# A two-layer graph kernel: a separate stream of A for the node support, the edge cell moved into its own chunk, one product for three heads, and the chunk loop written out

## The chip, the cores and the metric

The kernel runs on one core of a Trainium2 chip. The metric is the device time of one execution in microseconds (us); three runs of the kernel before gave 1378.48 to 1380.12 us, median 1379.7 us.

## The reference, cut to what matters

There are 4096 nodes of 128 features, and a dense 4096 x 4096 matrix `adj` in float32 (non-negative here, with a full diagonal). Everything is in float32.

```python
h = relu(layernorm(x));  x = x + relu(adj @ (h @ W) + b)        # the layer
h = relu(layernorm(x))
A = adj - diag(adj)                                             # no diagonal
node_support = A @ h
edge_output = gru(node_support, h, edge weights)                # the edge cell
for k in range(3):                                              # the heads
    hW = h @ gat_W[k]
    e+ , e- = leaky_relu of (A > 0) @ hW and (A < 0) @ hW, times gat_a[k]
    att = softmax over j of (e+[j] where A > 0, e-[j] where A < 0)
    edge_support += (att * A) @ hW / 3
node_output = gru(edge_support, h, node weights)                # the node cell
out = x + diag * edge_output + diag * node_output
```

`gru` has two gates (sigmoid, computed as tanh of the half), a candidate (tanh) and the mixture of candidate and h.

## The kernel before, in words

`adj` is read transposed, in 8 chunks of 512 destination columns and 32 tiles of 128 source rows (256 tiles in all). A matmul here is float32, 128 x 128 weights against 512 columns, and stands in the trace as two records, since TensorE takes float32 in two passes. The engines run in this order:

- **Layer** (0 to 266 us). TensorE multiplies each tile (`products`, L452), ScalarE takes signs (L656), VectorE packs them as one byte per edge (L862) into `big`. A comes through `ring1`, 4 slots of 2 tiles (512 KB each). After the last tile of a chunk come `apply_w0` (L468), `residual` and `normalise` on VectorE, `transpose_h` (L475) and `project` (L481). For the last chunk nothing is left to run beside them.
- **Masks** (281 to 353 us). Two passes of `mask_products` (L518), 32 turns each. VectorE makes a mask per turn (L947) and reduces the turn's sums (L970); between the passes it works out window weights (L1033 to L1004).
- **Heads** (368 to 1354 us). Per chunk c and tile `it`: VectorE writes three arguments (L1177), ScalarE takes three exponentials (L764), VectorE multiplies each with the tile of A (L1190) into `wgt`, a ring of 4 tiles, and TensorE multiplies the three with h (L560, banks 0 to 2). TensorE also multiplies the same tile of A itself with h: `a4_support` (L548, bank 3), the node support. These read A from `a4`, 4 slots of 4 tiles (1 MB), loaded by SyncE (L383) once TensorE has finished with a slot (`tile_done`). GpSimd multiplies the diagonal block out of every slot first (`clean`, L1345), and both TensorE and VectorE wait for that (`a4_clean`). In chunk 0 the support runs 9 tiles ahead of the heads (`AHEAD`): 6 + 3 of them stand ahead of the first heads tile, on both sides of `spread_guards` (L568).
- **Cells.** Both cells of chunk c are worked out in chunk c + 1 (`after`, L602 on TensorE, with its counterparts on the other engines), the last chunk's after all tiles: 24.2 us in which only the cells run. Their TensorE part is 3 matmuls each for `hidden` (L600), 3 for `gatw` (L610), 3 with the support (L615, L619), 3 with the heads' sum (L626, L628), and 4 small transposes (L633): 15 matmuls.

Chunk 0 is written out; chunks 1 to 7 are one loop in every engine's program (`Fori`). At tile 15 of chunk 0 SyncE stores the guards and denominators as rows, waits until they are in memory, and loads them back broadcast over the partitions (L407 to L415, `load_rows` L401).

The order of the work around the change is written by hand in each engine's program. What waits for what near the heads:

```python
pe.wait_ge(a4_clean, c * NG + (g + 1))             # L545: support, each 4th tile
pe.wait_ge(w_ready, c * (NT * HEADS) + (6 + it * HEADS + k + 1))   # L557: each head
dve.wait_ge(tile_done, c * NT + (it + 1))          # L1187: slot of wgt free
sp.wait_ge(tile_done, c * NT + (4 + GRP * (g + 1)))   # L434: slot of a4 free
```

## Time and profile before

| | us |
|---|---|
| median of 3 runs | 1379.7 |
| profiled execution | 1379.85 |
| its span (first to last instruction) | 1378.0 |
| TensorE busy (share of the span) | 1309.7 (95%) |
| VectorE busy | 1179.0 (86%) |
| ScalarE busy | 695.4 (50%) |
| GpSimd busy | 144.2 (10%) |
| TensorE in the chain that ended last | 75% of the span |
| VectorE in the chain that ended last | 15% of the span |
| read from HBM | 155.74 MB |
| mean granted clock of TensorE | 0.969 of full |

The profile is of one execution. "Busy" is the time in which an engine had an instruction under way, so two overlapping instructions count once, while the mean duration of a group counts each in full. The profiled execution took 1.85 us more than its span.

### The profile page before, as it was taken

What the parts mean: (1) busy time and instruction counts of PE and PEld (TensorE: products, weight loads), DVE (VectorE), ACT (ScalarE), POOL (GpSimd) and SP (SyncE); (2) the same over time, 40 slices, a digit from 0 to 9 for tenths busy, and PEclk for the clock granted to TensorE, in tenths of its full rate; (3) what the DMA queues carried; (4) which work ended last, traced back from release to release, by engine and by line L of the source; (5) the groups of instructions that cost most, each with busy time, mean ns of one, the idle gap of its engine ahead of it and who ended that gap; (6) DMA issues with size and microseconds to landing.
All of it is one profiled execution on the core that took longest, in us unless ns stands there. A gap on an engine that the chain in (4) does not pass through costs nothing.

```text
span 1378.0 us, 18673 instructions
## 1 busy us (share of the span) xinstructions
PE 1309.7 (95%) x5060; PEld 615.0 (45%) x5060; DVE 1179.0 (86%) x2407; ACT 695.4 (50%) x1026; POOL 144.2 (10%) x96
## 2 busy tenths in 40 slices
PE   5999999786897999999999999999999999999997
PEld 2444444386543444444444444444444444444443
DVE  6677767789798979997997999799979979997994
ACT  5665655400355545555555455455545545554561
POOL 0000000002014111111111111111011101111100
PEclk9999999957998999999999999999999999999998
DMA  8798889513014311421331133113123211421100
GB/s 261 237 303 298 304 297 301 198 38 123 1 65 129 108 61 62 138 84 61 107 114 62 61 107 115 56 68 128 62 76 122 84 61 61 135 86 61 61 23 8
DMA packets 53017, 162.87 MB, mean 118 GB/s; under 512 B 4752, under 2 KB 18512, under 8 KB 44752
## 3 DMA queue, kind: packets, MB, share of 16 engines
q1 hardware_dynamic: 46416, 155.85, 33.6%
q10 hardware_dynamic: 6528, 6.29, 1.3%
q14 instruction: 58, 0.48, 0.1%
q8 instruction: 15, 0.25, 0.1%
HBM read 155.74 MB, written 6.39 MB: 118 GB/s over the span
## 4 chain that ended last, share of the span: by engine, by line
PE 75%; DVE 15%; issue 4%; DMA 3%; ACT 2%; POOL 1%; DVEq 0%; ACTq 0%; POOLq 0%; SPq 0%
PE bank L560 40%; PE bank L548 12%; PE bank L461 10%; PE bank L518 4%; DVE big L1177 4%; DVE big L1190 3%; PE bank L600 3%; DMA ring<-in_adjT 3%; PE bank L610 1%; PE bank L615 1%; POOL big L1345 1%; ACT sgn L656 1%; PE bank L626 1%; DVE big L862 1%; ACT S L690 1%
## 5 line engine op out<-in xcount | busy, mean ns | idle before, releaser
L560 PE MATMUL bank<-big,h 128*128 128x512 f32 x1536 | 705.8, 596 | 6.7 <-DVE big L1190 6.7
L764 ACT ACTIVATE big<-big,vecs 128x512 f32<-128x512 f32 x768 | 499.5, 713 | 353.1 <-DVE big L1177 353.1
L1190 DVE TENSOR_TENSOR big<-big 128x512 f32<-128x512 f32 x768 | 481.8, 680 | 7.6 <-PE bank L560 7.3
L560 PEld LDWEIGHTS bank<-big,h 128*128 128x128 f32 x1536 | 291.5, 191 | 383.6 <-issue 307.9
L1177 DVE TENSOR_SCALAR big<-big,vecs 128x512 f32 (+1 forms) x768 | 381.6, 552 | 9.7 <-issue 9.2
L548 PE MATMUL bank<-big,h 128*128 128x512 f32 x512 | 261.5, 595 | 9.0 <-POOL big L1345 8.2
L461 PE MATMUL bank<-ring,S 128*128 128x512 f32 x512 | 232.4, 607 | 17.9 <-DVE S L857 9.4
L1345 POOL TENSOR_TENSOR big<-big,small 128x512 f32<-128x512 f32 x64 | 112.1, 1752 | 622.4 <-DMA big<-in_adjT 622.4
L656 ACT ACTIVATE sgn<-ring 128x1024 bf16<-128x1024 f32 x128 | 132.2, 1053 | 70.1 <-DMA ring<-in_adjT 56.0
L461 PEld LDWEIGHTS bank<-ring,S 128*128 128x128 f32 x512 | 95.6, 193 | 137.8 <-issue 106.7
L548 PEld LDWEIGHTS bank<-big,h 128*128 128x128 f32 x512 | 97.0, 191 | 128.2 <-issue 118.2
L862 DVE TENSOR_SCALAR big<-sgn 128x1024 uint8<-128x1024 bf16 x128 | 88.4, 691 | 64.8 <-ACT sgn L656 63.6
L1207 DVE TENSOR_SCALAR ring<-bank,small 128x512 f32<-128x512 f32 x15 | 11.3, 751 | 75.2 <-PE bank L619 75.2
L867 DVE TENSOR_TENSOR wsum<-wsum,big 128x256 uint32<-128x256 uint32 x128 | 54.5, 426 | 4.4
L947 DVE TENSOR_SCALAR S<-big 128x1024 uint32 (+1 forms) x64 | 47.2, 742 | 4.0 <-issue 3.3
L600 PE MATMUL bank<-S,sgn 128*128 128x512 f32 x96 | 43.8, 592 | 0.0
L518 PE MATMUL bank<-ring,S 128*128 128x54 bf16 x1024 | 31.0, 191 | 12.3 <-DVE ring L1004 12.1
L782 ACT ACTIVATE S<-bank,small 128x512 f32<-128x512 f32 x15 | 10.3, 687 | 56.8 <-PE bank L615 31.3
L518 PEld LDWEIGHTS bank<-ring,S 128*128 128x128 fp8e4 x1024 | 30.4, 99 | 12.9 <-issue 12.6
L1355 POOL TENSOR_TENSOR ring<-S,ring 128x512 f32<-128x512 f32 x14 | 18.7, 1333 | 156.8 <-ACT ring L788 156.8
L518 PE MATMUL bank<-mvU,S 128*128 128x21 bf16 x1024 | 28.3, 180 | 3.0 <-DVE mvU L1004 3.0
L518 PEld LDWEIGHTS bank<-mvU,S 128*128 128x128 fp8e4 x1024 | 28.0, 104 | 3.4 <-issue 3.1
(161 smaller groups left out, 420.3 us busy)
## 6 DMA issues: line engine op xcount, KB each, us to landing
ring<-in_adjT SPq DMA_DIRECT2D x128, 512.0 KB, 4.8
big<-in_adjT SPq DMA_DIRECT2D x64, 1024.0 KB, 4.8
big<-rden_scratch SPq DMA_DIRECT2D x8, 768.0 KB, 9.5
big<-guard_scratch SPq DMA_DIRECT2D x7, 768.0 KB, 7.4
xr<-in_x SPq DMA_DIRECT2D x8, 256.0 KB, 5.9
x_scratch<-xr ACTq DMA_DIRECT2D x8, 256.0 KB, 5.4
hT_scratch<-gT ACTq DMA_DIRECT2D x8, 256.0 KB, 4.1
S<-hT_scratch SPq DMA_DIRECT2D x8, 256.0 KB, 2.7
```

Source lines behind the costliest of these rows:

```text
L461: last = nc.tensor.matmul(bank[OUT[jc % 2]][:, :], S[:, it, :], ring1[:, g % RING1, r, :], start=(it == 0), stop=(it == NT - 1))
L518: last = nc.tensor.matmul(bank[b][:, 0:cols], masks[:, b * sides + s, it, :], moving[:, s, it, :], start=(s == 0 and it == 0), stop=(s == ...
L548: nc.tensor.matmul(bank[3][:, :], h[:, it, :], a4[:, g % RING, r, :], start=(it == 0), stop=(it == NT - 1))
L560: last = nc.tensor.matmul(bank[k][:, :], h[:, it, :], wgt[:, it % RING, k, :], start=(it == 0), stop=(it == NT - 1))
L600: nc.tensor.matmul(bank[b][:, :], whh[:, cell, gate, :], hTc, start=True, stop=(gate == 2))
L656: nc.scalar.activation(sgn[:, g % 2, :], ring1[:, g % RING1, :, :], ACT.Sign).then_inc(a1_used_act, 1)
L764: nc.scalar.activation(expo[:, it % 2, k, :], args[:, it % 2, k, :], ACT.Exp, bias=scores[:, it, k:k + 1]).then_inc(e_ready, 1)
L862: nc.vector.tensor_scalar(codes8[:, jc * QT:(jc + 1) * QT, g * GRP1:(g + 1) * GRP1, :].rearrange("p n t j -> p t n j"), sgn[:, g % 2, :].r ...
L867: own.step(nc.vector.tensor_tensor(any_bits, any_bits, code32[:, jc * QT:(jc + 1) * QT, g * GRP1:(g + 1) * GRP1, :], ALU.bitwise_or), wait ...
L1177: nc.vector.tensor_scalar(arg, row, caps[:, it, k:k + 1], None, ALU.min).then_inc(arg4_ready, 1)
L1190: nc.vector.tensor_tensor(wgt[:, it % RING, k, :], expo[:, it % 2, k, :], a4[:, (it // GRP) % RING, it % GRP, :], ALU.mult)\
L1345: nc.gpsimd.tensor_tensor(blocks, blocks, m[:, None, :].to_broadcast([P, GRP, P]), ALU.mult).then_inc(a4_clean, 1)
```

## The change

- **Support.** `a4_support` goes. The 256 support matmuls (`support`, numbered s) take A a second time, through `ring1` and a stream of its own of 128 loads of 512 KB (`load_s`); within a chunk they begin with the tile behind the diagonal blocks, which come last and are the only ones cleaned (`clean_support`). FILL = 44 of them are put at fixed places ahead of the first heads tile: 2 ahead of the last `apply_w0`, 8 ahead of its `transpose_h`, 2 ahead of `project`, 4 ahead of the first mask pass, 16 between the passes, 6 + 6 around `spread_guards`. The other 212 stand ahead of the heads tiles by `plan`, evenly up to tile 236 (`SUP_END`), 2 per tile at most, and none for 3 tiles after a chunk's sum is complete. After each chunk's last one TensorE waits for its own matmul before it signals `sup_done`.
- **Heads.** The three products of a tile become one instruction over 3 x 512 columns, with A's tile broadcast, and one semaphore step. TensorE waits once per tile. A slot of `a4` is loaded again when VectorE's product is done. Only the slot that holds the diagonal is cleaned (8 of 64), and only VectorE waits for that.
- **Cells.** The edge cell of chunk c is worked out in chunk c (tiles 20 to 28); the node cell in chunk c + 1 at tiles 1 to 19. The last node cell is written out on its own: `hidden` ahead of the last tile, each head's sum taken as soon as it is ready, and the last additions arranged so that fewer wait for the candidate.
- **Other.** All 8 chunks are written out. The four small VectorE steps at L1151 to L1155 move into the masks. Weights of the cells are loaded after the masks (they lie in the new buffer `work` with the masks' scratch); the bias is loaded at the start. `sup`, `caps` and `offI` get buffers of their own.

```diff
+SUP_END = 236
+def support_plan():
+    plan, done, s, pause = [], {}, FILL, 0
+    for T in range(NS):
+        want = min(NS, FILL + -(-(T + 1) * (NS - FILL) // SUP_END))
+        first = s
+        while s < want and T >= pause and s - first < 2:
+            s += 1
+            if s % NT == 0:
+                done[T] = s // NT - 1
+                pause = T + 3
+                break
+        plan.append(range(first, s))
...
             for T in range(NS):
...
+                if it % GRP == 0 and n < NC * NG:
+                    sp.wait_ge(w_ready, 2 + T + GRP)
+                    load4(n // NG, n % NG)
+                for s in plan[T]:
+                    G = s // GRP1 + RING1
+                    if s % GRP1 == GRP1 - 1 and G < NC * NG1:
+                        sp.wait_ge(s_used, G - RING1 + 1)
+                        load_s(G)
...
+            def support(numbers):
+                for s in numbers:
+                    G, it = s // GRP1, support_tile(s)
+                    if s % GRP1 == 0:
+                        pe.wait_ge(a1_in[G % RING1], 16 * (NC * NG1 // RING1) + 16 * (G // RING1 + 1))
+                        if s % NT >= NT - QT:
+                            pe.wait_ge(s_clean, s // NT * (QT // GRP1) + (s % NT - (NT - QT)) // GRP1 + 1)
+                    if s % NT == 0 and s > 0:
+                        pe.wait_ge(sup_taken, s // NT)
+                    last = nc.tensor.matmul(bank[SUP][:, :], h[:, it, :], ring1[:, G % RING1, s % GRP1, :],
+                                            start=(s % NT == 0), stop=(s % NT == NT - 1))
...
+                    if s % NT == NT - 1:
+                        pe.wait_ge(s_used, (s + 1) // GRP1)
+                        pe.sem_inc(sup_done, 1)
...
-            def tile(c, it):
...
-                for k in range(HEADS):
-                    pe.wait_ge(w_ready, c * (NT * HEADS) + (6 + it * HEADS + k + 1))
+            def heads(T):
+                c, it = T // NT, T % NT
+                pe.wait_ge(w_ready, 2 + T + 1)
+                for k in range(HEADS):
...
+            def weights(T):
+                dve.wait_ge(e_ready, 2 * HEADS + (T + 1) * HEADS)
+                dve.wait_ge(tile_done, T + 1)
...
+                nc.vector.tensor_tensor(wgt[:, T % RING, :, :], expo[:, T % 2, :, :],
+                                        edges[:, None, :].to_broadcast([P, HEADS, CH]), ALU.mult).then_inc(w_ready, 1)
...
-            with pe.Fori(1, NC) as c:
-                after(c, "start")
-                for it in range(NT):
-                    tile(c, it)
-                    after(c, it)
-            for it in ["start", *range(NT)]:
-                after(NC, it, last_chunk=True)
+            for T in range(NS):
+                c, it = T // NT, T % NT
+                if it == 0 and c > 0:
+                    pe.wait_ge(cand_ready, 2 * c - 1)
+                    hidden(1, c - 1)
+                support(plan[T])
...
+                heads(T)
...
+                after(T)
+                if T == NS - 2:
+                    pe.wait_ge(cand_ready, 2 * NC - 1)
+                    hidden(1, NC - 1).then_inc(hid_done, 1)
+            node_sum(NC - 1)
+            pe.wait_ge(es_ready, NC)
...
```

Three places show what moves. The first is TensorE's queue after the layer's last tile of A. Before:

```order
L461 MATMUL bank<-ring,S 128x512 x8
L468 MATMUL bank<-w,zT 128x128 x4
L475 MATMUL bank<-ident,h 128x128 x4
L481 MATMUL bank<-V,gT 128x6 x4
L524 TENSOR_LOAD tops
```

With the change, where L530 is `support`:

```order
L497 MATMUL bank<-ring,S 128x512 x8
L530 MATMUL bank<-ring,h 128x512 x2
L504 MATMUL bank<-w,work 128x128 x4
L530 MATMUL bank<-ring,h 128x512 x8
L511 MATMUL bank<-ident,h 128x128 x4
L530 MATMUL bank<-ring,h 128x512 x2
L517 MATMUL bank<-V,work 128x6 x4
L530 MATMUL bank<-ring,h 128x512 x4
L586 TENSOR_LOAD tops
```

16 support matmuls now stand in four places where the queue had none.

The second is TensorE's end. Before, all of this stood behind the last heads tile:

```order
L600 MATMUL bank<-S,sgn 128x512 x3
L610 MATMUL bank<-S,zT 128x512 x3
L615 MATMUL bank<-S,gT 128x512 x2
L619 MATMUL bank<-S,gT 128x512
L600 MATMUL bank<-S,sgn 128x512 x3
L626 MATMUL bank<-S,gT 128x512 x2
L628 MATMUL bank<-S,gT 128x512
L633 MATMUL bank<-ident,big 128x128 x4
```

With the change (L612 is a heads matmul, L653 `hidden`, L664 and L666 the edge cell's inputs, L659 `node_sum`):

```order
L653 MATMUL bank<-S,work 128x512 x3
L612 MATMUL bank<-big,h 128x512 x3
L664 MATMUL bank<-sup,work 128x512 x2
L666 MATMUL bank<-sup,work 128x512
L612 MATMUL bank<-big,h 128x512 x27
L653 MATMUL bank<-S,work 128x512 x3
L612 MATMUL bank<-big,h 128x512 x3
L659 MATMUL bank<-S,wT 128x512 x3
L711 MATMUL bank<-S,work 128x512
L712 MATMUL bank<-S,work 128x512
L713 MATMUL bank<-S,work 128x512
L671 MATMUL bank<-ident,big 128x128 x4
```

Nine of the 15 matmuls now stand ahead of the last heads matmul, six and the transposes behind it.

The third is VectorE in the heads, one tile with its waits. Before:

```order
L1177 TENSOR_SCALAR big<-big,vecs 128x512 [waits e_ready] x3
L1185 REGISTER_ALU
L1187 REGISTER_ALU [waits e_ready]
L1190 TENSOR_TENSOR big<-big 128x512 [waits tile_done]
L1185 REGISTER_ALU
L1190 TENSOR_TENSOR big<-big 128x512 [waits e_ready]
L1185 REGISTER_ALU
L1190 TENSOR_TENSOR big<-big 128x512 [waits e_ready]
```

With the change, two tiles, the second of which starts a new slot of A, and the output of a chunk between them:

```order
L1267 TENSOR_SCALAR big<-big,caps 128x512 [waits e_ready] x3
L1275 TENSOR_TENSOR big<-big 128x1536 [waits tile_done,e_ready]
L1300 SCALAR_TENSOR_TENSOR big<-bank4,small,big 128x128 [waits out_stored,x1c_in,yT_done]
L1300 SCALAR_TENSOR_TENSOR big<-bank4,small,big 128x128 x3
L1267 TENSOR_SCALAR big<-big,caps 128x512 [waits e_ready] x3
L1275 TENSOR_TENSOR big<-big 128x1536 [waits a4_in1,tile_done,e_ready]
```

The three products are one, and it waits for A's load itself where it waited for GpSimd's cleaning.

## Rows read from the trace of the kernel before

**Rows 1.** Windows of the three stages: us, engines' busy time (instructions), granted clock, DMA share, GB/s:

```profile
0.00:266.00 266.00, 246.03 (x664) 113.71 (x664) 189.59 (x510) 153.41 (x184) 0.99 (x7) 0.99 0.86 284
266.00:368.50 102.50, 75.29 (x2095) 66.72 (x2094) 84.37 (x224) 7.82 (x14) 8.84 (x8) 0.73 0.16 57
368.50:1353.80 985.30, 974.14 (x2268) 428.35 (x2269) 892.95 (x1655) 529.03 (x822) 134.40 (x81) 0.99 0.24 82
```

**Rows 2.** Groups by line and form: count, busy us, mean ns, idle before:

```profile
L560 PE MATMUL bank<-big,h 128*128 128x512 f32 x1536 | 705.8, 596 | 6.7 <-DVE big L1190 6.7
L1190 DVE TENSOR_TENSOR big<-big 128x512 f32<-128x512 f32 x768 | 481.8, 680 | 7.6 <-PE bank L560 7.3 <-ACT big L764 0.3
...
L1345 POOL TENSOR_TENSOR big<-big,small 128x512 f32<-128x512 f32 x64 | 112.1, 1752 | 622.4 <-DMA big<-in_adjT 622.4
...
L1084 DVE TENSOR_TENSOR ring<-ring 128x576 f32<-128x576 f32 x1 | 0.8, 759 | 0.0
```

**Rows 3.** Timeline of TensorE, one chunk: start us, us, what, count, idle before:

```profile
658.88 2.84 PE L560 MATMUL bank<-big,h 128*128 128x512 f32 x6 [0.18 <-DVE big L1190]
...
680.44 1.02 PE L548 MATMUL bank<-big,h 128*128 128x512 f32 x2
...
683.87 1.02 PE L548 MATMUL bank<-big,h 128*128 128x512 f32 x2
...
783.16 2.41 PE L560 MATMUL bank<-big,h 128*128 128x512 f32 x5 [0.18 <-DVE big L1190]
```

**Rows 4.** Windows between layer and heads (clock is the column after POOL):

```profile
270.00:274.00 4.00, 0.00 (x0) 0.00 (x0) 3.44 (x20) 0.20 (x1) 0.00 (x0) 0.72 0.17 66
281.00:300.00 19.00, 19.00 (x691) 18.77 (x692) 17.22 (x44) 0.00 (x0) 0.00 (x0) 0.50 0.11 32
321.00:325.00 4.00, 3.66 (x82) 3.69 (x83) 3.23 (x13) 0.00 (x0) 0.52 (x1) 0.50 0.03 8
```

**Rows 5.** Timeline of TensorE from the layer's end to the first mask pass:

```profile
267.11 1.16 PE L468 MATMUL bank<-w,zT 128*128 128x128 f32 x8 [0.68 <-ACT zT L662]
274.24 1.12 PE L475 MATMUL bank<-ident,h 128*128 128x128 f32 x4 [5.97 <-DVE h L892]
276.03 1.88 PE L481 MATMUL bank<-V,gT 128*128 128x6 f32 x8 [0.67 <-ACT gT L675]
280.94 28.34 PE L518 MATMUL bank<-mvU,S 128*128 128x21 bf16 x1024 [3.03 <-DVE mvU L1004]
```

**Rows 6.** Timeline of the second mask pass: TensorE, and VectorE's first sum:

```profile
321.34 31.24 PE L518 MATMUL bank<-ring,S 128*128 128x54 bf16 x1024 [12.07 <-DVE ring L1004]
...
324.38 0.21 DVE L970 TENSOR_REDUCE wsum<-bank 128x54 f32 x1
```

**Rows 7.** Timeline ahead of the first heads tile:

```profile
361.18 3.60 PE L548 MATMUL bank<-big,h 128*128 128x512 f32 x8
...
365.41 2.46 DVE L1177 TENSOR_SCALAR big<-big,vecs 128x512 f32<-128x512 f32 x6 [3.70 <-issue]
...
368.53 5.49 PE L560 MATMUL bank<-big,h 128*128 128x512 f32 x6 [3.75 <-DVE big L1190]
```

**Rows 8.** Timeline around tile 20 of chunk 0:

```profile
431.01 13.34 POOL L1345 TENSOR_TENSOR big<-big,small 128x512 f32<-128x512 f32 x1 [12.65 <-DMA big<-in_adjT]
...
444.40 2.08 PE L548 MATMUL bank<-big,h 128*128 128x512 f32 x2 [8.23 <-POOL big L1345]
446.27 4.22 PE L560 MATMUL bank<-big,h 128*128 128x512 f32 x6
```

**Rows 9.** Timeline of the end, from the last heads matmul on:

```profile
1353.84 2.74 PE L600 MATMUL bank<-S,sgn 128*128 128x512 f32 x6
1354.04 1.89 DVE L1198 TENSOR_TENSOR S<-bank,big 128x512 f32<-128x512 f32 x3 [8.47 <-PE bank L560]
...
1366.06 0.69 ACT L782 ACTIVATE big<-bank,small 128x512 f32<-128x512 f32 x1 [1.34 <-PE bank L626]
...
1375.30 0.39 ACTq L792 DMA_DIRECT2D out<-ring  x1
```

681 lines of the change are left out of this document (360 added, 321 removed).

## The prediction

> **What bounds the kernel now.** I read the windows of the stages first [rows 1]. In the heads (368.5 to 1353.8 us) TensorE is busy 974.1 of 985.3 us, VectorE 893.0, ScalarE 529.0, and DMA has a share of 0.24 at 82 GB/s. The groups by line [rows 2] say what TensorE does there; its mean of 596 ns is of one of two overlapped records, so I take the price of a matmul from start to start in the timeline of one chunk [rows 3]: a tile of four matmuls takes 683.87 - 680.44 = 3.43 us, 0.858 us each. A chunk takes 783.16 - 658.88 = 124.3 us; its 128 + 15 matmuls account for 122.7. The other 1.6 us are transposes, the loop's edge and short waits for VectorE. So in this stage a matmul taken out of TensorE's queue is worth 0.858 us, unless VectorE takes over. Outside it TensorE is not the bound: between 266 and 368.5 us it is busy for 75.3 of 102.5 us, at a mean clock of 0.73 [rows 1], waiting for VectorE's chain. That is where the change puts work.
>
> **The change, part by part.** The sum is against the profiled execution's 1379.85 us (1378.0 of span and 1.85 around it), which is 0.15 above the median of the runs.
>
> *Support moved out of the heads.* Of 256 support matmuls 9 stand ahead of the heads today and 44 after the change: 35 x 0.858 = **-30.0**.
>
> *Cells moved into them.* The last chunk's edge cell (6 matmuls) and the node cell's `hidden` (3) now stand ahead of the last heads matmul: 9 x 0.858 = **+7.7**.
>
> *The gap after the layer.* TensorE sat idle 0.68, 5.97, 0.67 and 3.03 us there [rows 5], 10.4 in all; 2 + 8 + 2 + 4 supports take 13.7 at full clock. Not all of the excess of 3.4 is delay, since the clock, 0.72 on average in 270 to 274 us and half (1.2 GHz) after it [rows 4, 5], now has no idle time in which to fall: L475 and L481 took 1.12 and 1.88 us at half clock and give back about 1.4, and part of what is left falls into waits for copies. Between 0 and 3.4 I take +0.9.
>
> *The gap between the mask passes.* It was 12.07 us [rows 6]. 16 supports take 13.7 us at full clock. The row of 281 to 300 us [rows 4] shows a granted clock of 0.50 (1.2 GHz) with TensorE busy for all of its 19 us, and the second pass, 12 us of idle time later, still began at 0.50; so I don't expect the first pass to keep or raise the clock, and the supports would start at half clock. What that costs I read from the two restarts at half clock in the heads: six records took 5.49 us instead of 2.74 [rows 7], and eight took 6.3 instead of 3.8 [rows 8]. With 2.6 added it is 16.3 us, and the second pass starts 0.9 + 4.2 = 5.1 us later, near 326.4. Its first sum stood at 324.38, 3.0 after TensorE's start, while a turn takes 31.24 / 32 = 0.98 [rows 6]: about 2 us of that delay are free, and the first sum comes at 327.4. The four small steps now ahead of it (0.8 in all) fit into this. From there the pass runs as before: +3.1 in all, with -0.5 to +7 as ends (full clock and no excess; a late load of A or late cleaning of the diagonal on top).
> The Trainium skill (TensorE: Matmul & The Clock Gate, Why this matters for your kernels) says that a TensorE without long idle gaps keeps its high clock. By it the queue, now without a gap from the layer on, would run at full clock here and the sum would be 2.6 us lower; the row of the first pass speaks against it, as there the engine was busy throughout at half clock.
>
> *First heads tile.* From the second pass on, the chain is VectorE's: small steps, then 3.70 us of its own issue time, arguments at 365.41, heads at 368.53 [rows 7]. Four small steps leave it (-0.8), and the first matmul now waits for three exponentials and the whole product instead of one of each (+1.1): +0.3. Together **+3.4** ahead of the heads. Meanwhile TensorE had 12 matmuls and then 3.75 us idle [rows 7]; with 16 the idle time is near 1.7. An idle of 0.68 left the clock up [rows 5] and one of 3.75 brought it down to half. 1.7 is nearer the former: the half-clock start goes, 5.49 - 2.74 = **-2.7** (0 if it stays).
>
> *The stall in chunk 0.* TensorE sat 8.23 us for GpSimd, whose cleaning took 13.34 us where the group's mean is 1.75 [rows 2, 8], in a stretch in which VectorE ran without a pause; then it ran at half clock: 2.08 + 4.22 instead of 1.02 + 2.74, 2.5 more. Now neither the heads' nor chunk 0's support wait for a cleaning there, and what is still cleaned is asked for 6 to 8 tiles (over 20 us) ahead: **-10.7**. What is late next is SyncE, which stands still while the rows are stored; 8 supports and 12 tiles of A are loaded by then, some 30 us.
> The Trainium skill (SBUF — State Buffer, Who interferes with whom) has the two engines lock each other out of a shared port, for a whole instruction, when VectorE reads two inputs from SBUF and GpSimd reads too. That is what the 13.34 us look like, and by it the longer fused product locks for longer at a time; the cover above is larger than that.
>
> *Loop and drains.* Without the loop's edge TensorE saves about 0.2 us in each of 7 turns: **-1.3**. Seven times it waits for its own matmul before `sup_done`: the end's signal takes 0.2 (L1198 starts 0.20 after L600 does [rows 9]), and loading the next weights as much: 7 x 0.4 = **+2.8** (0 to 5).
>
> *The fused product.* Three products take 481.8 / 256 = 1.88 us of VectorE's time per tile. No row has one of 1536 columns; between 512 and 576 columns the time grows from 680 to 759 ns [rows 2], which scaled up gives 1.94, and 1.6 would be without any fixed part. I take 1.75. VectorE's load in the heads falls from 893 to about 860 us, with GpSimd's 56 cleanings fewer to collide with. It is not on TensorE's path: **0**, as long as the ring of four tiles keeps TensorE fed. The SyncE queue has 128 loads more; 212 x 0.262 = 55.6 MB fall into the heads, which raises 82 GB/s to about 143, half of the 284 that the layer shows [rows 1]: 0.
>
> *The end.* From the last heads matmul (1353.84) to the end it is 1378.0 - 1353.84 = 24.2 us [rows 9]. Now: the last head's sum (0.9 with its signal), one matmul and a copy (1.8), one matmul and a tanh (1.8; ScalarE's took 0.69 [rows 9]), the second gate behind it (0.9 more before the candidate can be taken), tanh (0.8), two products on VectorE (1.5; the other three are done beside ScalarE), transposes and output (2.5), and the store, which took 2.7 from its issue at 1375.30. With signals of 0.2 at the eight changes of engine it is 14.7: **-9.5** (-7 to -11).
>
> The sum: -30.0 + 7.7 + 3.4 - 2.7 - 10.7 - 1.3 + 2.8 - 9.5 = -40.3. 1379.85 - 40.3 = 1339.6; I say **1340**.
>
> **The rivals.**
> (a) *VectorE or ScalarE loses its lead.* Gates are now waited for by ScalarE two tiles behind TensorE's matmuls instead of three, `take_support` stands in between, and in the last 20 tiles TensorE needs 3 x 0.858 = 2.6 us per tile and VectorE 2.46 / 2 for the arguments [rows 7] and 1.75 for the product, 3.0. For it: the 0.18 us waits for VectorE already in the chunk [rows 3]. Against: some 90 us less work than TensorE over the stage. It would cost 1 to 3 us a chunk: +8 to +24, about 1352.
> (b) *The stall stays in another form*: SyncE in its wait for the rows, or the cleaning of the diagonal, holds the support's ring back. +10.7: 1350.
> (c) *Full clock between the passes*, as the page on TensorE would have it: -2.6, 1337.
> (d) *The gaps take nothing*: every support put there delays the chain by its own time, as TensorE would be the bound there too. 35 matmuls give back 30.0: 1370. Against it: 27 us of idle time [rows 1].
> (e) *Slower: VectorE becomes the bound through the fused product.* If the broadcast operand makes it slow, VectorE's stage is 893 + 256 x (p - 1.88) for a product of p us. It overtakes the whole gain when the stage is over 992 us, at p = 2.27; at 2.5 it is 1052, which with the 372 ahead, the end of 14.7 and 1.85 gives 1440. Against it: L1084 with 576 columns costs no more per column than L1190.
> (f) *DMA.* The Trainium skill (SBUF — State Buffer, A bandwidth-pool intuition that's wrong) calls HBM almost always the bottleneck of the whole. If the added 55.6 MB came on top at 284 GB/s they would cost 196 us: 1536. The share of 0.24 speaks against it [rows 1].
>
> **How the numbers follow.** The forecast has 0.55, (a) 0.20, (b) 0.10, (c) 0.10, (d) 0.03, (e) and (f) 0.01 each. The forecast's own ends, with its terms' bounds, are 1333 and 1347; with (c), (b) and most of (a) the range is 1331 to 1356. All but (e), (f) are faster by more than 0.2% (2.8 us, about what a measurement of this kernel can tell from no change): 0.97 faster, 0.01 the same, 0.02 slower.
>
> **What would show it.** The first heads matmul near 372 us at full clock; no idle time of TensorE over 1 us near tile 20; chunks of 119 to 121 us; the fused product between 1.6 and 1.9 us; 14 to 16 us from the last heads matmul to the end. Chunks over 122 us with TensorE waiting for VectorE would speak for (a), a hole after the row stores for (b), a second pass that starts before 325 us for (c) and one after 330 us, with the heads as late, for a part of (d). I am wrong if the time is above 1356.

## Result and profile after

The changed kernel takes **1362.9 us** (median of 4 runs, 1360.2 to 1366.0) against 1379.7: ratio 0.987, 95% interval 0.985 to 0.989. It is faster, as forecast, but by 17 us (1.3%) instead of 40, and 7 us above the range. Its profiled execution took 1363.3 us with a span of 1361.5.

Windows of the changed kernel at its own three stages (layer, masks, heads), columns as in [rows 1]:

```profile
0.00:270.60 270.60, 245.58 (x664) 113.61 (x665) 189.93 (x511) 152.99 (x184) 1.28 (x8) 0.99 0.86 283
270.60:385.70 115.10, 104.56 (x2166) 78.47 (x2164) 85.13 (x223) 9.67 (x16) 4.13 (x5) 0.85 0.47 160
385.70:1346.20 960.50, 950.75 (x2217) 417.69 (x2218) 838.22 (x1151) 529.15 (x822) 67.38 (x43) 1.00 0.41 140
```

The heads last 24.8 us less, but they begin 17.2 us later, where I had said 3.4 (4.3 of the 17.2 are the scatter of the layer, see experiment 1). Groups by line, beside [rows 2]:

```profile
L612 PE MATMUL bank<-big,h 128*128 128x512 f32 x1536 | 701.7, 596 | 12.7 <-DVE big L1275 11.3 <-PE bank L530 0.5
...
L1275 DVE TENSOR_TENSOR big<-big 128x1536 f32<-128x1536 f32 x256 | 447.6, 1749 | 23.3 <-ACT big L838 23.2
```

The fused product takes 1.75 us, as taken. TensorE waits 11.3 us for VectorE in the heads now, where it was 6.7. Timeline of TensorE in the changed kernel from the last support ahead of the first mask pass (L580 is `mask_products`, L530 the support) to the first heads tile (L612), beside [rows 5 to 7]:

```profile
283.05 3.68 PE L530 MATMUL bank<-ring,h 128*128 128x512 f32 x8
286.57 0.20 PE L580 MATMUL bank<-mvU,S 128*128 128x21 bf16 x2
288.16 3.38 PE L580 MATMUL bank<-mvU,S 128*128 128x21 bf16 x125 [1.39 <-issue]
292.73 0.20 PE L580 MATMUL bank<-mvU,S 128*128 128x21 bf16 x1 [1.20 <-issue]
293.34 26.36 PE L580 MATMUL bank<-mvU,S 128*128 128x21 bf16 x896 [0.41 <-DVE vecs L1054]
319.56 11.36 PE L530 MATMUL bank<-ring,h 128*128 128x512 f32 x24
331.80 3.67 PE L530 MATMUL bank<-ring,h 128*128 128x512 f32 x8 [0.89 <-POOL ring L1429]
336.35 2.40 PE L580 MATMUL bank<-work,S 128*128 128x54 bf16 x83 [0.88 <-DVE S L1031]
340.46 27.72 PE L580 MATMUL bank<-work,S 128*128 128x54 bf16 x941 [1.71 <-issue]
...
385.70 4.51 PE L612 MATMUL bank<-big,h 128*128 128x512 f32 x6 [2.90 <-DVE big L1275]
```

Two things stand there that I had not put into the sum: pauses that the trace calls "issue", in which TensorE waits for no engine, inside the mask passes; and a half-clock start of the heads, which was to go. VectorE ahead of the heads, in the changed kernel:

```profile
372.94 1.90 DVE L1184 TENSOR_TENSOR S<-ident,vecs 128x512 f32<-128x512 f32 x3
381.21 2.46 DVE L1267 TENSOR_SCALAR big<-big,caps 128x512 f32<-128x512 f32 x6 [6.38 <-issue]
```

Its own "issue" pause is 6.38 us, against 3.70 [rows 7].

The stages side by side, from the start times of TensorE's records in each trace (a "loss" is the sum of what start-to-start distances in the heads exceed the usual 0.429 us of a record, where one exceeds it; the "pauses" are the sum of the start-to-start distances over 0.15 us in the first mask pass, where 0.03 is usual):

| us | before | after | difference | forecast |
|---|---|---|---|---|
| layer ends | 266.3 | 270.6 | +4.3 | 0 |
| gap ahead of pass 1 | 14.7 | 16.0 | +1.3 | +0.9 |
| pass 1 (pauses in it) | 28.2 (0.5) | 33.0 (5.5) | +4.8 | 0 |
| gap ahead of pass 2 | 12.2 | 16.8 | +4.6 | +4.2 |
| pass 2 | 31.1 | 31.6 | +0.5 | -2.0 |
| gap ahead of the heads | 16.1 | 17.7 | +1.6 | +0.3 |
| heads (losses in them) | 985.3 (21.5) | 960.5 (19.0) | -24.8 | -34.2 |
| end | 24.2 | 15.3 | -8.9 | -9.5 |

### The profile page after: what moved, and what is told of

The parts are those of the page before. It is cut to its first block, busy times and chain, and to the rows that moved or that the text cites. A ratio compares the mean times of both kernels' runs of the same rounds, so it can differ in the third digit from the quotient of the medians.

```text
span 1361.5 us, 14925 instructions
## 1 busy us (share of the span) xinstructions
PE 1307.5 (96%) x5060; PEld 612.4 (45%) x5060; DVE 1119.6 (82%) x1895; ACT 694.5 (51%) x1026; POOL 72.8 (5%) x56
## 4 chain that ended last, share of the span: by engine, by line
PE 73%; DVE 13%; issue 7%; DMA 3%; ACT 3%; POOL 0%; DVEq 0%; ACTq 0%; POOLq 0%; SPq 0%
PE bank L612 39%; PE bank L530 12%; PE bank L497 8%; PE bank L580 4%; DVE big L1275 3%; DMA ring<-in_adjT 3%; DVE big L1267 3%; PE bank L653 3%; PE bank L664 2%; PE bank L659 2%; ACT work L723 1%; DVE big L946 1%; PE bank L666 1%; ACT big L838 1%; ACT S L757 1%
## 5 line engine op out<-in xcount | busy, mean ns | idle before, releaser
L612 PE MATMUL bank<-big,h 128*128 128x512 f32 x1536 | 701.7, 596 | 12.7 <-DVE big L1275 11.3
L1275 DVE TENSOR_TENSOR big<-big 128x1536 f32<-128x1536 f32 x256 | 447.6, 1749 | 23.3 <-ACT big L838 23.2
L612 PEld LDWEIGHTS bank<-big,h 128*128 128x128 f32 x1536 | 290.9, 191 | 389.1 <-issue 361.3
L1267 DVE TENSOR_SCALAR big<-big,caps 128x512 f32<-128x512 f32 x768 | 355.5, 516 | 6.9 <-issue 6.4
L530 PE MATMUL bank<-ring,h 128*128 128x512 f32 x512 | 254.9, 594 | 1.5 <-POOL ring L1429 0.9
L723 ACT ACTIVATE work<-ring 128x1024 bf16<-128x1024 f32 x128 | 131.8, 1053 | 71.3 <-DMA ring<-in_adjT 51.5
L530 PEld LDWEIGHTS bank<-ring,h 128*128 128x128 f32 x512 | 96.7, 191 | 119.7 <-issue 118.8
L946 DVE TENSOR_SCALAR big<-work 128x1024 uint8<-128x1024 bf16 x128 | 88.4, 690 | 68.9 <-ACT work L723 67.7
L1454 POOL TENSOR_TENSOR big<-S,big 128x512 f32<-128x512 f32 x15 | 21.1, 1405 | 466.2 <-ACT big L851 466.2
L653 PE MATMUL bank<-S,work 128*128 128x512 f32 x96 | 43.8, 592 | 0.0
L1429 POOL TENSOR_TENSOR ring<-ring,offI 128x256 f32<-128x256 f32 x16 | 27.1, 1696 | 308.2 <-DMA ring<-in_adjT 308.2
L580 PE MATMUL bank<-mvU,S 128*128 128x21 bf16 x1024 | 29.6, 179 | 3.5 <-issue 2.6
L580 PE MATMUL bank<-work,S 128*128 128x54 bf16 x1024 | 30.1, 190 | 2.6 <-issue 1.7
L580 PEld LDWEIGHTS bank<-work,S 128*128 128x128 fp8e4 x1024 | 29.7, 98 | 3.8 <-issue 3.5
L580 PEld LDWEIGHTS bank<-mvU,S 128*128 128x128 fp8e4 x1024 | 28.5, 103 | 5.2 <-issue 4.9
```

Source lines behind the costliest of these rows:

```text
L530: last = nc.tensor.matmul(bank[SUP][:, :], h[:, it, :], ring1[:, G % RING1, s % GRP1, :], start=(s % NT == 0), stop=(s % NT == NT - 1))
L580: last = nc.tensor.matmul(bank[MASK_BANKS[b]][:, 0:cols], masks[:, b * sides + s, it, :], moving[:, s, it, :], start=(s == 0 and it == 0), ...
L612: last = nc.tensor.matmul(bank[k][:, :], h[:, it, :], wgt[:, T % RING, k, :], start=(it == 0), stop=(it == NT - 1))
L653: last = nc.tensor.matmul(bank[b][:, :], whh[:, cell, gate, :], hTc[c % 2], start=True, stop=(gate == 2))
L723: nc.scalar.activation(sgn[:, g % 2, :], ring1[:, g % RING1, :, :], ACT.Sign).then_inc(a1_used_act, 1)
L946: nc.vector.tensor_scalar(codes8[:, jc * QT:(jc + 1) * QT, g * GRP1:(g + 1) * GRP1, :].rearrange("p n t j -> p t n j"), sgn[:, g % 2, :].r ...
```

## Experiments

From `quiet_gap` to `three_products` each is the changed kernel with the edit shown; ratios are to the kernel before on the same chip, whose median there was 1379.7 to 1383.4 us. So a difference in us between two of the runs is good to some 3 to 4 us, and the ratios are the better guide. Where a text says "the change", the changed kernel is meant.

### 1. The kernel before, once more

> The kernel before, once more, for the stage that neither theory explains: the layer, whose last matmul ended at 265.4 us in the profile of before and 270.6 us in that of the changed kernel, though its instructions are the same up to the last chunk. If that is chance of the single execution, this run can end the layer anywhere from 265 to 271 us; if it lies with the changed program (where its buffers or its code are), this run ends it at 265 to 266 again and all variants of the changed kernel at 269 or later.

1382.7 us (one run). Its layer ends at 270.3 us, in the profile shown before at 266.3; over all profiles taken, of both kernels and of the edits, it ends between 265.2 and 270.7. So the +4.3 in the table's first row is within the scatter of single executions, as the kernel before shows it by itself, and I don't count it to the change. It also means that a profile's end is good to some 4 us only, while its stages can be compared.

### 2. What makes the pauses in the first pass

Three edits: the loads of the first 12 support tiles left out (`quiet_gap`: the support of the first chunk is then another), the fills ahead of pass 1 left to the heads (`no_gap1`), and those ahead of pass 2 (`no_gap2`).

```diff
# quiet_gap
-  sp.dma_start(ring1[:, G % RING1, :, :], aT_v[...]).then_inc(a1_in[G % RING1], 16)
+  if G < 12: sp.sem_inc(a1_in[G % RING1], 16)
+  else: sp.dma_start(ring1[:, G % RING1, :, :], aT_v[...]).then_inc(a1_in[G % RING1], 16)
# no_gap1
-FILL_Z, FILL_LN, FILL_T, FILL_U, FILL_E, FILL_G = 2, 8, 2, 4, 16, 12
+FILL_Z, FILL_LN, FILL_T, FILL_U, FILL_E, FILL_G = 0, 0, 0, 0, 16, 12
# no_gap2
+FILL_Z, FILL_LN, FILL_T, FILL_U, FILL_E, FILL_G = 2, 8, 2, 4, 0, 12
```

(With 28 fills instead of 44, the last two stop short of the first chunk's diagonal, so GpSimd's cleaning of it and `take_support(0)` move to their regular places in the heads.)

> The changed kernel without the first 12 loads of the support stream (the 24 first support matmuls take what lies in the ring, so the support of the first chunk is another). Theory A: TensorE's pauses with no releaser in the first mask pass (1.39, 1.20 and 0.41 us, pass 33.1 us against 28.5 before) come from the branch into the pass, whose instructions must come while the DMA queues are full of A (0.91 share before the pass, 0.17 in the kernel before). Then the pass is back to 28 to 29 us and the kernel at 1357 to 1359. Rival B: they come from the longer program itself, or from the supports in TensorE's queue, traffic or not; then the pass stays at 32 to 34 us and the kernel at 1361 to 1365. The pause of 1.71 us in the second pass has its traffic left and should stay under A too.

> The changed kernel without the 16 support matmuls ahead of the first mask pass; they are taken in the heads instead. Theory A: the heads grow by 16 x 0.858 = 13.7 us, the gap before the pass shrinks by 0 to 1, and the pass loses its pauses (4.6), if no loads run there: 13.7 - 5 = +8 to +9, 1371. Rival C: the supports in this gap took as much as they gave, as everything behind them came later: within 2 us of the changed kernel, 1361 to 1365.

> The changed kernel without the 16 support matmuls between the mask passes. The gap measured 16.8 us against 12.0 before, and the second pass began with a pause. Theory A: the heads grow by 13.7, the gap shrinks by 4.8 and the pause of 1.7 goes: +7, 1370. Rival C: within 2 us of the changed kernel, as the delay of the passes takes all of it.

Measured: `quiet_gap` 1358.7 us (0.983, 0.981 to 0.986), `no_gap1` 1374.7 (0.995, 0.993 to 0.996), `no_gap2` 1370.6 (0.993, 0.991 to 0.995). Both fills pay: without them the kernel is 11.8 and 7.7 us slower than with them. Rival (d), that the gaps take nothing, is out. (The sum of the losses in the heads hardly moves, 20.8 and 20.5 us for 19.0; where they lie does, see experiment 4.)

The pauses of pass 1 are 5.4 us in `no_gap2`, 2.7 in `quiet_gap` and 0.2 in `no_gap1`. Timeline of TensorE in `quiet_gap`:

```profile
286.67 3.35 PE L583 MATMUL bank<-mvU,S 128*128 128x21 bf16 x127
290.26 0.19 PE L583 MATMUL bank<-mvU,S 128*128 128x21 bf16 x1 [0.23 <-issue]
```

The pass takes 30.1 us, between the two lengths that I had set against each other. It helps to part the pauses: in the changed kernel 3.6 us of them lie in the pass's first 128 matmuls and 1.9 behind them, in `quiet_gap` 1.0 and 1.6. So most of the first part goes with the loads, and the rest stays. What `no_gap1` has besides is the 3 us in which TensorE stands ready for the pass and waits for VectorE. The next run gives it that wait and keeps the transfers: only the four supports right ahead of the pass go to the heads.

```diff
# idle_pass1
+FILL_Z, FILL_LN, FILL_T, FILL_U, FILL_E, FILL_G = 2, 8, 2, 0, 16, 12
```

> The changed kernel without the 4 support matmuls right ahead of the first mask pass (taken in the heads: +3.4 us), all loads left in. The quiet variant kept 2.7 of the 5.5 us that pauses take in the first pass, the variant without any supports there kept 0.2. Theory A1: the pauses need both, traffic and a TensorE that comes to the branch without having waited; with about 3 us of waiting left in front of the pass they fall under 1.5 us although the loads still run, and the kernel is within 2 us of the changed one. Rival A2: traffic alone makes them; then they stay at 4 to 5.5 us and the kernel is 3 us slower, 1366.

1355.3 us (0.981, 0.980 to 0.983), **7.5 us less** than the change. Timeline of TensorE in `idle_pass1`:

```profile
275.07 1.88 PE L530 MATMUL bank<-ring,h 128*128 128x512 f32 x4
276.79 0.95 PE L517 MATMUL bank<-V,work 128*128 128x6 f32 x8
280.58 28.71 PE L580 MATMUL bank<-mvU,S 128*128 128x21 bf16 x1024 [2.84 <-DVE mvU L1088]
309.14 15.09 PE L530 MATMUL bank<-ring,h 128*128 128x512 f32 x32
324.07 28.77 PE L580 MATMUL bank<-work,S 128*128 128x54 bf16 x1024
```

The pass runs through (its pauses are 0.8 us). What TensorE does ahead of it is a branch and a loop: it reads whether there are negative edges, and jumps to one of two versions of `mask_products`, whose turn is 128 matmuls long. In the changed kernel 2 matmuls ran, then came a pause, 125, a pause, and 1 (128 in all, the first turn); the other 896 have distances of 0.16 to 0.29 us at or just behind the edges of the turns, 1.9 in all, and no long one. Of the 4.8 us by which the pass is longer than before, 3.2 are lost in the first turn and 1.6 behind it. The DMA view of the changed kernel, in the windows 285.7 to 286.7 and 290.4 to 291.5 us, has one packet each of the instruction queue q8 (its columns: packets, MB, share):

```profile
q8 instruction: 1, 0.02, 6.0%
```
```profile
q8 instruction: 1, 0.02, 5.6%
```

and none in the two pauses behind them. So each pause ends 1.2 to 1.5 us after a packet of instructions has come. It is so for every pause of over 0.3 us in the first turn, in all the profiles that have one, but for the one of 0.61 behind the first turn's last matmul, which is in part a wait for VectorE (0.41 in the row of 293.34). In `quiet_gap` the first of the two packets comes 3.0 us ahead of the pass instead of 0.85, and the first pause is missing. I read it as TensorE's code that is fetched after the jump: a TensorE that comes early and waits for data hides it, one that comes with a full queue of work from the left doesn't. The packets aren't tied to an engine in the trace, so that link is an inference; that the wait ahead removes the pauses is measured. The change and the four edits in which TensorE goes straight from supports into the pass, with all loads, have 5.3 to 5.9 us of pauses; the profiles with 2.8 us or more of waiting ahead of the pass, those of the kernel before among them, have 0.2, 0.5, 0.5, 0.5, 0.6, 0.8, 1.3 and 2.3. So the wait takes most of it away, not always all.

The second pass shows that this is not the whole rule. Its long pauses (1.71 us in the changed kernel) end 1.4 to 1.6 us after such a packet too. But `idle_pass1`, `order_drain`, `end_246` and `weights_later` come to it with TensorE busy to the last and have none, while the changed kernel had waited 0.88 us, and in `no_gap1` a pause of 2.56 us stands ahead of it and a second one behind its 115th matmul:

```profile
328.24 3.27 PE L580 MATMUL bank<-work,S 128*128 128x54 bf16 x115 [2.56 <-issue]
334.96 27.66 PE L580 MATMUL bank<-work,S 128*128 128x54 bf16 x909 [3.45 <-issue]
```

What decides when the packet is asked for stays open.

Of the 7.5 us some are scatter of the layer: without that stage the two profiles differ by 4.7. The first pass is 4.5 us shorter in `idle_pass1`, the second 3.0 and the gap ahead of that 1.9; the heads, with four matmuls more, are 3.6 longer and the gap ahead of them 1.6.

### 3. The pause of VectorE ahead of the heads

`quiet_gap3` holds back the weights' loads and the six late support loads until the first arguments are written, and takes 8 instead of 12 supports into this gap.

```diff
+            sp.wait_ge(arg4_ready, 1)
             for dst, name in ((wih[:, 0], "edge_WihT"), ...
-FILL_Z, FILL_LN, FILL_T, FILL_U, FILL_E, FILL_G = 2, 8, 2, 4, 16, 12
+FILL_Z, FILL_LN, FILL_T, FILL_U, FILL_E, FILL_G = 2, 8, 2, 4, 16, 8
# and TensorE's wait for the weights from tile 0 to the first cell (diff in 6)
```

> The changed kernel with the cells' weights and the support loads from the 21st on held back until VectorE's first arguments are out, and 8 instead of 12 supports ahead of the heads. VectorE's issue time between its last guard product and those arguments was 5.4 us before (1.73 + 3.70) and 6.4, 8.9, 9.0 and 8.1 in the four profiles of the changed kernel and its variants. Theory A (VectorE's instructions at its branches wait behind the loads): it falls to 5 to 6 us, the gap between the second pass and the first heads tile to about 16; with 4 supports more in the heads (+3.4) the kernel is at 1362 to 1366. Rival B (it is the longer jump over the written-out program): it stays at 8 to 9 and the kernel at 1366 or more.

1368.6 us (0.991, 0.989 to 0.993): slower than the change by 5.7. Timelines of VectorE and TensorE in `quiet_gap3`:

```profile
376.16 2.47 DVE L1268 TENSOR_SCALAR big<-big,caps 128x512 f32<-128x512 f32 x6 [5.55 <-issue]
...
384.28 2.07 PE L531 MATMUL bank<-ring,h 128*128 128x512 f32 x2 [8.54 <-DMA ring<-in_adjT]
```

VectorE's pause is the shortest of all versions of the change (5.55 us, others 6.3 to 9.8), as theory A had it, but the edit made a hole of its own: the first support of the heads' queue was one of those held back, and TensorE stood 8.54 us for it, with the finished heads product behind it. The run says something of the pause and nothing of its price. `weights_later` in experiment 6 is without that hole.

### 4. Drains, and GpSimd's order

```diff
# order_drain, TensorE
-                    if s % NT == NT - 1:
-                        pe.wait_ge(s_used, (s + 1) // GRP1)
-                        pe.sem_inc(sup_done, 1)
# ScalarE
-                act.wait_ge(sup_done, c + 1)
+                act.wait_ge(s_used, (c + 1) * NT // GRP1)
# GpSimd
-                for s in plan[min(T + 6, NS - 1)] if T + 6 < NS else ():
+                for s in plan[min(T + 3, NS - 1)] if T + 3 < NS else ():
```

> The changed kernel with two waits taken out, at places far apart in the trace: ScalarE waits for TensorE's last support matmul by its own count (s_used) instead of TensorE waiting for itself, and GpSimd cleans the support's diagonal 3 instead of 6 tiles ahead. Drain: seven pauses of 0.39 us in the heads (at 460, 595, 729, 865, 1004, 1140 and 1272 us) vanish, -2.7. Order: at 966 to 972 us in chunk 4 VectorE waited 5.2 us for a difference that stood behind a cleaning which waited for its load, and TensorE lost 3.0 us and 1.6 at half clock. If the order in GpSimd's queue is the cause this goes, -4.6; if the load itself was late TensorE waits for it there instead. Both: 1355 to 1357; the losses in the heads, 22 us, fall to 15.

1354.4 us (0.980, 0.978 to 0.981), **8.5 us less** than the change. The run has two edits, and the trace tells them apart. The drain of the changed kernel at 595 us, in TensorE's timeline (1.18 us from the support's start to the next matmul, where two records take 0.86):

```profile
594.38 1.02 PE L530 MATMUL bank<-ring,h 128*128 128x512 f32 x2
595.56 4.96 PE L612 MATMUL bank<-big,h 128*128 128x512 f32 x11
```

and without it:

```profile
593.01 1.02 PE L530 MATMUL bank<-ring,h 128*128 128x512 f32 x2
593.86 6.60 PE L609 MATMUL bank<-big,h 128*128 128x512 f32 x15
```

Seven of these are 2.7 us. The larger part is one place in chunk 4 of the changed kernel:

```profile
970.03 0.73 POOL L1429 TENSOR_TENSOR ring<-ring,offI 128x256 f32<-128x256 f32 x1 [58.12 <-DMA ring<-in_adjT]
970.72 1.26 POOL L1454 TENSOR_TENSOR big<-S,big 128x512 f32<-128x512 f32 x1
...
972.02 1.20 DVE L1291 SCALAR_TENSOR_TENSOR big<-S,big 128x512 f32<-128x512 f32 x1 [5.19 <-POOL big L1454]
...
976.85 4.38 PE L612 MATMUL bank<-big,h 128*128 128x512 f32 x6 [2.85 <-DVE big L1275]
```

GpSimd asks for its cleanings (L1429) 6 tiles ahead. Here the load for it came late, the cell's `difference` (L1454) stood behind it in GpSimd's program, VectorE stood for that 5.19 us, TensorE for VectorE 2.85, and then six records ran at half clock: 4.7 us together. In `order_drain` the same `difference` runs first, and the cleaning later:

```profile
955.84 1.27 POOL L1451 TENSOR_TENSOR big<-S,big 128x512 f32<-128x512 f32 x1 [46.62 <-ACT big L848]
968.38 2.42 POOL L1426 TENSOR_TENSOR ring<-ring,offI 128x256 f32<-128x256 f32 x2 [11.27 <-DMA ring<-in_adjT]
```

TensorE's losses in the heads are 13.1 us, 5.9 less; the rest of the 8.5 lies in pass 2 (3.1 shorter) and in the scatter of the stages ahead of the heads.

The hole isn't tied to chunk 4. Where the supports' plan is another, a cleaning whose load is late stands ahead of a `difference` elsewhere: in `no_gap1` and `no_gap2` near 485 us in chunk 0 (TensorE idle for 3.84 and 3.90 us), in `idle_pass1` in chunks 3 and 4 (2.06 and 2.49). In the five runs with three tiles it is nowhere.

### 5. Is the fused product worth nothing?

```diff
-                nc.vector.tensor_tensor(wgt[:, T % RING, :, :], expo[:, T % 2, :, :],
-                                        edges[:, None, :].to_broadcast([P, HEADS, CH]), ALU.mult).then_inc(w_ready, 1)
+                for k in range(HEADS):
+                    last = nc.vector.tensor_tensor(wgt[:, T % RING, k, :], expo[:, T % 2, k, :], edges, ALU.mult)
+                last.then_inc(w_ready, 1)
```

> The changed kernel with three products of 512 columns per tile again, one signal behind the third. VectorE then needs 1.88 instead of 1.75 us per tile for them. Theory (TensorE is the bound up to tile 236, VectorE behind it): chunks 1 to 6 stay at their lengths and the last 20 tiles lose 20 x 0.13 = 2.6 us more, 1365 to 1366. Rival: the product is worth nothing at all, 1363, or VectorE's load matters all along, 1370 and more.

1378.8 us (0.9985, 0.9973 to 0.9997): **16 us more** than the change, where I had expected 2 to 3. Without the fused product nearly the whole gain is gone. TensorE's losses in the heads are 33.4 us instead of 19.0. The largest is in chunk 0, timeline of GpSimd and TensorE in `three_products`:

```profile
439.51 18.42 POOL L1430 TENSOR_TENSOR ring<-ring,offI 128x256 f32<-128x256 f32 x1 [12.32 <-DMA ring<-in_adjT]
...
458.07 2.05 PE L530 MATMUL bank<-ring,h 128*128 128x512 f32 x2 [5.85 <-POOL ring L1430]
```

This is the stall of [rows 8] again: one cleaning of 18.42 us where 0.72 is usual, and half clock after it (8.1 us together). In the changed kernel the same instruction takes 11.59 us:

```profile
438.88 11.59 POOL L1429 TENSOR_TENSOR ring<-ring,offI 128x256 f32<-128x256 f32 x1 [12.06 <-DMA ring<-in_adjT]
```

which the supports' lead covers: the next one runs at 453.78, 3.3 us after the cleaning's end. Windows of both (439 to 450, 450 to 457 us; VectorE is the third column of busy time), the changed kernel:

```profile
439.00:450.00 11.00, 11.00 (x27) 4.83 (x26) 11.00 (x16) 7.74 (x12) 11.00 (x1) 1.00 0.62 131
450.00:457.00 7.00, 7.00 (x18) 3.15 (x17) 6.09 (x8) 1.95 (x3) 0.47 (x1) 1.00 0.91 315
```

and `three_products`:

```profile
439.00:450.00 11.00, 11.00 (x27) 4.83 (x26) 11.00 (x23) 6.99 (x11) 10.49 (x1) 1.00 0.70 142
450.00:457.00 7.00, 2.22 (x6) 0.68 (x4) 7.00 (x15) 2.75 (x5) 7.00 (x1) 0.88 1.00 315
```

In both, GpSimd is held for as long as VectorE runs without a break, and VectorE does so while it works its way back to a full ring of products. With the fused product it takes 2.86 us per tile against TensorE's 3.43 and gains 0.57; with three it takes 3.00 and gains 0.43. So the break comes later, and too late for the support.

That GpSimd waits for VectorE's first break holds over more than this pair. Ten profiles have such a cleaning of 6.0 to 18.4 us near 440 us. In seven of them VectorE's first idle time of 0.18 us or more since its start begins 0.6 us ahead of its end; in the other three, the changed kernel's among them, it ends within a VectorE instruction that takes 0.5 us longer than its like. But the 0.13 us per tile isn't all that sets the length. With the fused product it is 6.0 to 15.9 us, this row being of `weights_later`:

```profile
428.47 15.75 POOL L1427 TENSOR_TENSOR ring<-ring,offI 128x256 f32<-128x256 f32 x1 [90.74 <-DMA ring<-in_adjT]
```

It starts 10 us earlier there, and TensorE waits for nothing behind it. So that three products make this stall is measured once, as a part of the whole 16 us; that they make it by the slower catching up is my reading. Three products with GpSimd's later order weren't run.

The other losses: 0.8 us more about 480 to 498 us, 2.0 more at the hole of chunk 4 (6.7 for 4.7), 2.7 more in the last 20 tiles, as the expectation had it (20 x 0.13), and 0.8 of small ones.

### 6. Versions that beat both

`best` is `idle_pass1` with `order_drain`. `end_246` and `weights_later` add one edit to it each, `combined` both:

```diff
# end_246
-SUP_END = 236
+SUP_END = 246
# weights_later: the five loads behind the six support loads
+            sp.wait_ge(arg4_ready, 1)
             for dst, name in ((wih[:, 0], "edge_WihT"), ...
# and TensorE's wait for them from tile 0 to the first cell
-                if T == 0:
-                    pe.wait_ge(late_in, 80)
+                    if c == 0:
+                        pe.wait_ge(late_in, 80)
                     pe.wait_ge(hT_in, (c + 1) * 16)
```

> The change with three edits that each were run or seen alone: the four supports ahead of the first mask pass are left to the heads (idle_pass1), and no wait of TensorE for its own matmul at the end of a support, and GpSimd asked for its cleanings 3 instead of 6 tiles ahead (order_drain). If the causes are separate, as the theory has it (instruction fetch of TensorE at the branch; drains and GpSimd's order in the heads), the gains add: idle_pass1 stood 7.5 us under the change and order_drain 8.5, so 1346 to 1349 us, a first pass under 29.5 us, losses of TensorE in the heads near 13 us, no idle time over 1 us near tile 144. Rival: the two take the same slack (the chain of VectorE is the bound of the heads), and the time stays near 1354.

> best, with the supports spread until tile 246 instead of 236. In the last 20 tiles TensorE has 2.6 us of work per tile and VectorE 3.0, so TensorE waits there for VectorE, 7.8 us in the change. If it is that, ten of these tiles get supports to fill the wait, and as many supports are gone from the tiles before, where TensorE is the bound: 3 to 4 us less than best. If the waits come from the work on the last cells (outputs, cells) rather than from the rate, nothing changes (within 1 us). Slower, if the last support then comes so late that the end (15.3 us from the last heads matmul) grows: over 17 us there.

> best, with the five loads of the cells' weights behind the support loads and behind the first arguments of the heads, and TensorE's wait for them moved from tile 0 to the first cell. Between the guard products and the first arguments VectorE stands in its own issue for 3.7 us in the kernel before, 5.5 where all loads were held back (quiet_gap3) and 6.3 to 9.0 in the others. If it is the transfers under way that lengthen its instruction fetch, it is under 6.5 us here and the heads begin 1.5 to 3 us earlier than in best, the time falls as much. If the support loads or the loads of A for the heads are the ones, it stays at 8 and nothing changes.

`best`: 1350.0 us (0.976, 0.973 to 0.979), just above the 1346 to 1349 that I had set: the two gains add for the most part, 12.9 us of the 16.0. `end_246`: 1345.3 (0.972, 0.970 to 0.974). In the changed kernel the last 20 tiles, from tile 236 at 1277.5 us on, lose 9.0 us (the 7.8 of the expectation are those of the last 60 us alone), in waits such as these of TensorE for VectorE:

```profile
1296.00 5.70 PE L612 MATMUL bank<-big,h 128*128 128x512 f32 x12 [0.87 <-DVE big L1275]
...
1302.75 2.84 PE L612 MATMUL bank<-big,h 128*128 128x512 f32 x6 [1.05 <-DVE big L1275]
...
1335.46 5.70 PE L612 MATMUL bank<-big,h 128*128 128x512 f32 x12 [1.34 <-DVE big L1275]
```

With supports until tile 246 they lose 4.7, where `best` loses 9.4 and the change 9.0, with the end unchanged at 15.3 us; so it is the rate there, for about half of them. `weights_later`: 1348.1 (0.975, 0.973 to 0.977), with these rows of VectorE and TensorE:

```profile
369.71 2.47 DVE L1265 TENSOR_SCALAR big<-big,caps 128x512 f32<-128x512 f32 x6 [7.13 <-issue]
...
374.11 2.84 PE L610 MATMUL bank<-big,h 128*128 128x512 f32 x6 [2.56 <-DVE big L1273]
```

The pause is 7.13 us where `best` has 7.78: above the 6.5 that I had set for the weights' loads as its cause. They are at most a small part; which transfers or what else makes it 6 to 9 us stays open. But TensorE's idle time fell to 2.56 us and the heads started at full clock (granted 1.00 from 374.1 to 378 us; 2.39 us of idle time and 1.00 in `combined`), where the first tile behind 2.90 us of it (the change, granted 0.62) and 3.31 (`best`, 0.55) ran at half for the most part.

> best with both further edits: supports until tile 246, and the weights' loads behind the first arguments. best stood at 1350.0 (ratio 0.976 to the kernel before), end_246 at 0.972 and weights_later at 0.975. If the two gains are real and separate (3 us less waiting in the last 20 tiles; VectorE's pause before the first arguments shorter, 7.1 us), the ratio is 0.970 to 0.973, 1341 to 1345 us. If the difference of either to best was the scatter of the single executions, it is 0.975 or more.

1345.4 us (5 runs, 1341.9 to 1347.2; 0.974, 0.973 to 0.976): **17.5 us less than the change and 35 less than the kernel before**. The ratio is above the 0.970 to 0.973 that I had set for two gains that add, and the intervals of `combined`, `end_246`, `weights_later` and `best` overlap: that `best` is beaten by one of the three isn't settled by the times, though the losses in the heads do fall (12.9, then 7.6). Windows of `combined`:

```profile
269.10:375.70 106.60, 99.77 (x2157) 75.82 (x2155) 83.15 (x223) 9.46 (x16) 4.00 (x5) 0.86 0.46 154
375.70:1328.20 952.50, 947.62 (x2224) 418.91 (x2225) 838.64 (x1151) 529.23 (x823) 68.13 (x43) 1.00 0.42 144
```

Its heads take 8.0 us less and the stage ahead of them 8.5 less than the changed kernel's, and TensorE is busy 947.6 of 952.5 us.

## Where the prediction held and where it failed

The mechanism was the forecast's: work that TensorE no longer has in the heads is worth 0.86 us per matmul, and the gaps take it. What failed are three steps: **the last 20 tiles, whose waits for VectorE were left out of the sum (9.0 us)**, **the first mask pass taken as unchanged behind a gap that is full (4.8 us)**, and **GpSimd's order, in which a late load holds up another engine's work (4.7 us)**. Point by point:

- *Support out, cells in* (-30.0, +7.7): right. TensorE's time in the heads without its losses is 985.3 - 21.5 = 963.8 us before and 960.5 - 19.0 = 941.5 after, 22.3 less.
- *The gap after the layer* (+0.9, ends 0 and 3.4): 1.3. Right in itself. But the sum had the first mask pass behind it unchanged, and this step failed first in time: the pass is 4.8 us longer. I had counted TensorE's 3.03 us ahead of it [rows 5] as idle time that is free to fill; with it filled, the pauses of experiment 2 appear. `idle_pass1`, without the four fills right ahead of it, is 7.5 us faster by the medians and 4.7 by the stages.
- *The gap between the passes* (second pass 5.1 later, clock at half at the start): 4.6 longer by itself, and close. The window from 319.5 to 325 us shows a granted clock of 0.85 and that from 325 to 336.3 of 1.00, so the clock came back in less time than in the restarts that I took it from. Of the 2 us that the pass was to make up nothing came: 1.71 us went into another "issue" pause in its first turn. In `idle_pass1`, without that pause, the pass is 2.5 us shorter than before, so the term was right but for it.
- *First heads tile* (+0.3, clock -2.7): 1.6, and the half clock stayed (4.51 us for six records, 1.8 more than the 2.74 at full clock). The failed step was to take VectorE's 3.70 us of issue as fixed. It was 6.38 in the change and 5.55 to 9.81 in the edits.
- *The stall in chunk 0* (-10.7): right, it is gone. But by a narrower margin than I said: GpSimd was held for 11.59 us there, and with three products the stall comes back.
- *Loop edges and drains* (-1.3, +2.8): the seven drains are 2.7 us. The edges were mis-sized, and here luck helped: TensorE's losses there were 7.7 us before, 1.1 in each turn instead of the 0.2 that I took, and they are gone.
- *The fused product* (0): this run has it, so it isn't in the miss, but as a price it was **wrong by 16 us**. I priced it on TensorE's path only. Of the 14.4 us more of losses without it, 8.1 are the stall in chunk 0 and 2.7 the rate of the last 20 tiles.
- *The end* (24.2 to 14.7): 15.3. The steps as listed add up to 14.5, not 14.7.
- *Rival (a), VectorE loses its lead* (+8 to +24, chance 0.20): true for the last 20 tiles, 9.0 us; `end_246` took about half of it back. Its own numbers, 3.0 us per tile for VectorE against 2.6 for TensorE, are 8 us in 20 tiles. They follow from rows and belonged in the sum, where I had put 0. That they come near 9.0 is in part chance: the steady wait is 0.28 us per tile (VectorE takes 2.86, not 3.0), and over 6 of the 9.0 us are five larger waits of 0.8 to 1.5 us, most of them where VectorE also has outputs (L1300) or a cell (L1291) to work out. The waits in the middle of the chunks that it spoke of didn't come.
- *Rival (b), the stall in another form* (+10.7, 0.10): in another place and smaller, 4.7 us in chunk 4, through GpSimd's order.
- (c) came half: the 24 supports at 319.56 take 11.36 us where 10.3 are usual, so 1.1 of excess for my 2.6. But its reason is out: pass 1 ran at a granted clock of 0.50 from 293.3 to 319.5 us, as in [rows 4], with TensorE busy for 25.64 of the 26.2 us, right after 1.00 in the gap ahead of it. The rule of the Trainium skill (TensorE: Matmul & The Clock Gate, Why this matters for your kernels) that a TensorE without long idle gaps keeps its high clock doesn't hold for this pass.
- (d) as a whole is out by experiment 2. Of its sign (a second pass after 330 us, with the heads as late) a part came: the pass began at 336.4 us, or 332.0 without the layer's 4.3, and the stage ahead of the heads is 12.6 us longer for the 30.0 that it took over.
- (e) is out by the product's 1.75 us, (f) by 283 GB/s in the layer and 140 in the heads, where TensorE never waits for a load of A.

What is missing of the forecast's 40.3 us in the profiles' own difference (1379.85 - 1363.28 = 16.6): 4.3 of the layer's scatter, 4.8 for pass 1, 2.5 for pass 2, 2.1 for gaps, 9.4 in the heads, 0.6 at the end: 23.7. The 9.4 are 9.0 (last 20 tiles), 4.7 (chunk 4), 1.6 (half clock of the first tile) and 0.7 (two short waits at 480 and 490 us), less 6.4 for the edges (7.7 gone where I had 1.3) and 0.2 of small change. So without the luck of the edges the miss would have been 30 us.

## What to carry to other kernels

An idle gap isn't free to fill just because the engine is idle in it. If a jump or a loop's first turn comes next, look for "issue" pauses in the first turn once the gap is full; here, leaving the 2.8 us right ahead of the pass empty made it 4.5 us shorter for four matmuls (3.4 us) put elsewhere. Put on an engine's in-order queue nothing that waits for a load ahead of what another engine needs now (GpSimd's six tiles ahead cost 4.7 us, three cost none). Where your rows say that for the last part of a stage another engine is slower, add that part to the sum and don't leave it to a rival. And where the shared part of an engine is full, price a saving by what it gives the starved one, not only by the critical path; undo each such part of a change once, since one that "costs nothing" may carry the rest.
